# Causal mask added to the scores by TensorE, one head per group of 32 array rows, in the attention stage of an eight-core hybrid kernel

## What was changed

The GpSimd products are gone. Before the first gang, a TensorE product with an identity transposes the mask (repeated for the four heads), and VectorE turns it into `later`, bf16, which is 0 where a key may be seen and a negative 1e30 where it may not. For each diagonal corner TensorE multiplies `later` by a 32-column identity (`eye`) and accumulates the result onto the scores in PSUM, ahead of the exponential. The scores' products take as operands only the 21 rows of their own head (`rows`) and not all 128 partitions; before, `q` was zero in the rows of the other heads. `q` is therefore stored without a copy for each head, and its clearing is gone. The mask products take 32 rows of the same group. There are 18 corners a head, so 2304 mask products in all.

```diff
-        q = sb("q", [P, 2, GANG, OWN], BF16)
+        q = sb("q", [P, 2, OWN], BF16)
...
-        mask = sb("mask", [P, PICKED])
+        mask = sb("mask", [P, GANG, PICKED])
+        ident = sb("ident", [P, P])
+        eye_raw = sb("eye_raw", [P, PICKED])
+        later = sb("later", [P, P], BF16)
+        eye = sb("eye", [P, PICKED], BF16)
...
-            pool.wait_ge(mask_in, 16)
-            for gang in range(GANGS):
-                for m, unit in enumerate(UNITS):
...
-                    pool.wait_ge(probs_done, n + 1)
-                    for b0, banks, c in corners(unit):
-                        corner = probs[:, n % PROBS, b0:b0 + banks, c:c + PICKED]
-                        kept = mask[:, :].rearrange("p (o j) -> p o j", o=1).broadcast_to([P, banks, PICKED])
-                        last = pool.tensor_tensor(corner, corner, kept, ALU.mult)
-                    last.then_inc(masked, 1)
...
-            for s in range(2):
-                dve.memset(q[:, s, :, :], 0.0).then_inc(q_padded, 1)
...
+            dve.wait_ge(mask_in, 48)
+            dve.tensor_copy(eye[:, :], eye_raw[:, :]).then_inc(later_done, 1)
+            dve.wait_ge(mask_mm, 1)
+            dve.tensor_scalar(later[:, :], ps[:, 0, 0:P], 1.0, -HIDDEN_KEY, ALU.subtract, ALU.mult).then_inc(later_done, 1)
...
+            pe.wait_ge(mask_in, 48)
+            nc.tensor.matmul(ps[:, 0, 0:P], mask[:, :, :].rearrange("p i j -> p (i j)"), ident[:, :], start=True,
+                             stop=True).then_inc(mask_mm, 1)
+            pe.wait_ge(later_done, 2)
...
                             kt, q0, cols, c = BINS[u][j]
+                            rows = slice(32 * i, 32 * i + QK_ROWS)
                             last = nc.tensor.matmul(ps[:, UNIT_BANKS * (n % 2) + b, c:c + cols],
-                                                    k[:, s, kt * P:(kt + 1) * P], q[:, s, i, q0:q0 + cols],
-                                                    start=True, stop=True)
+                                                    k[rows, s, kt * P:(kt + 1) * P], q[rows, s, q0:q0 + cols],
+                                                    start=True, stop=q0 != PICKED * kt)
+                    for b, (u, i) in enumerate(UNITS[m]):
+                        if j < len(BINS[u]) and BINS[u][j][1] == PICKED * BINS[u][j][0]:
+
+                            c = BINS[u][j][3]
+                            rows = slice(32 * i, 32 * i + PICKED)
+                            last = nc.tensor.matmul(ps[:, UNIT_BANKS * (n % 2) + b, c:c + PICKED], later[rows, :],
+                                                    eye[rows, :], start=False, stop=True)
...
-                    pe.wait_ge(masked, gang * sum(MASKED) + sum(MASKED[:LAST_UNIT[u] + 1]))
```

More of the change, by code:

```diff
@@ L1724 @@
 PROBS = max(at - (GANG * u) // UNIT_BANKS for (u, _), at in zip(PIECES, SUMS_AT)) + 1
[L1727 to L1736, removed]
+HIDDEN_KEY = -1e30
 EXPERTS = 8
@@ L1774, in attention_stage @@
         y_out = [sem("y_out0"), sem("y_out1")]
-        mask_in, q_padded, k_padded, cleared = sem("mask_in"), sem("q_padded"), sem("k_padded"), sem("cleared")
-        scores_done, probs_done, masked, half_summed, y_copied = (
-            sem("scores_done"), sem("probs_done"), sem("masked"), sem("half_summed"), sem("y_copied"))
+        mask_in, k_padded, cleared = sem("mask_in"), sem("k_padded"), sem("cleared")
+        mask_mm, later_done = sem("mask_mm"), sem("later_done")
+        scores_done, probs_done, half_summed, y_copied = (
+            sem("scores_done"), sem("probs_done"), sem("half_summed"), sem("y_copied"))
         block = ctx.enter_context(nc.Block())
@@ L1784, in _ @@
         def _(sp):
-            sp.dma_start(mask[:, :], w["mask"]).then_inc(mask_in, 16)
             def load(gang):
@@ L1792, in load @@
                 else:
-                    sp.wait_ge(q_padded, gang + 1)
                     sp.wait_ge(k_padded, gang + 1)
@@ L1797, in load @@
                     head = GANG * gang + i
-                    sp.dma_start(q[32 * i:32 * i + QK_ROWS, s, i, :], qrows_dram[head]).then_inc(heads_in[s], 16)
+                    sp.dma_start(q[32 * i:32 * i + QK_ROWS, s, :], qrows_dram[head]).then_inc(heads_in[s], 16)
                     first = 32 * i + SHIFT_ROWS
@@ L1803, in load @@
                                  ).then_inc(heads_in[s], 16)
+            for dst, src in ((mask[:, :, :], w["mask"].rearrange("p (o j) -> p o j", o=1).broadcast_to([P, GANG, PICKED])),
+                             (ident[:, :], w["ident"]), (eye_raw[:, :], w["strip_sum"])):
+                sp.dma_start(dst, src).then_inc(mask_in, 16)
             load(0)
@@ L1822, in _ @@
                 pool.memset(k[:, s, :], -1.0).then_inc(k_padded, 1)
-            pool.wait_ge(mask_in, 16)
-            for gang in range(GANGS):
-                for m, unit in enumerate(UNITS):
-                    if not MASKED[m]:
-                        continue
-                    n = gang * PER + m
-                    pool.wait_ge(probs_done, n + 1)
-                    for b0, banks, c in corners(unit):
-                        corner = probs[:, n % PROBS, b0:b0 + banks, c:c + PICKED]
-                        kept = mask[:, :].rearrange("p (o j) -> p o j", o=1).broadcast_to([P, banks, PICKED])
-                        last = pool.tensor_tensor(corner, corner, kept, ALU.mult)
-                    last.then_inc(masked, 1)
         @block.scalar
@@ L1870, in _ @@
         def _(pe):
-            pe.wait_ge(q_padded, 2)
             pe.wait_ge(k_padded, 2)
             pe.wait_ge(cleared, 2)
+            pe.wait_ge(mask_in, 48)
+            nc.tensor.matmul(ps[:, 0, 0:P], mask[:, :, :].rearrange("p i j -> p (i j)"), ident[:, :], start=True,
+                             stop=True).then_inc(mask_mm, 1)
+            pe.wait_ge(later_done, 2)
             def scores(gang, m):
```

## The program it belongs to

```python
HD = 2
H = C // HD                       # 256 // 2 = 128
q = _rmsnorm(heads(q), qn_w)
k = _rmsnorm(heads(k), kn_w)
v = heads(v)
scale = np.float32(1.0 / np.sqrt(HD))
att = jnp.einsum('bhtd,bhsd->bhts', q, k) * scale
causal = jnp.tril(jnp.ones((T, T), bool))
att = jnp.where(causal, att, jnp.float32(-1e+30))
att = jax.nn.softmax(att, axis=-1)
y = jnp.einsum('bhts,bhsd->bhtd', att, v)
```

## Baseline

| What | Value |
|---|---|
| Times of three runs | 2571.75, 2576.94 and 2670.56 us, median 2576.94 us |
| Profiled execution | 2573.62 us |
| Span of the profiled execution, slowest core | 2571.9 us (cores: 2551.5 to 2571.9 us) |
| Share of the span: PE, PEld, DVE, ACT, POOL | 77%, 50%, 55%, 74%, 48% |
| First and last start of the attention's exponentials | 1570.2 and 2286.2 us |
| GpSimd products with the mask | 1152 instructions, 344.9 us busy |

### One profiled run, no edit

The page is one execution under the profiler, slowest core; times in us unless marked ns, Lnnn a source line. Parts: engine busy times, 40 slices in busy tenths (PEclk is TensorE's granted clock), DMA queues, the critical chain, the costliest instruction groups (busy, mean ns, idle before and its releaser), DMA issues. The chain is left out here.

```text
span 2571.9 us, 44688 instructions; the slowest of 8 cores (2551.5 to 2571.9 us)
## 1 busy us (share of the span) xinstructions
PE 1983.9 (77%) x17834; PEld 1294.9 (50%) x17834; DVE 1416.4 (55%) x1332; ACT 1894.8 (74%) x2745; POOL 1234.2 (48%) x1611
## 2 busy tenths in 40 slices
PE   5689644643676776666666675999999999979999
PEld 3579511322343444434444552555555555548999
DVE  5577479995888888888888482000000000024664
ACT  3675366665999999999999065999999999953211
POOL 3000015643888888899999224444444444420000
PEclk7799866555989889888998887999999999987888
DMA  3000112228434242535441422000000000010221
GB/s 103 0 13 32 64 75 110 79 97 209 104 71 109 74 110 65 137 98 130 116 117 50 145 69 89 22 21 21 23 24 23 23 23 23 23 41 33 66 67 42
DMA packets 101198, 176.48 MB, mean 69 GB/s; under 512 B 14224, under 2 KB 63784, under 8 KB 99776
## 3 DMA queue, kind: packets, MB, share of 16 engines
q1 hardware_dynamic: 100992, 173.64, 23.4%
HBM read 119.79 MB, written 52.94 MB: 67 GB/s over the span
## 5 line engine op out<-in xcount | busy, mean ns | idle before, releaser
L1230 POOL TENSOR_TENSOR s_hc<-s_h,s_crep 128x768 f32<-128x768 f32 x384 | 698.5, 1841 | 119.4 <-DVE s_h L1270 116.4
L1844 ACT ACTIVATE s_probs<-s_ps 128x1536 f32<-128x1536 f32 (+1 forms) x512 | 642.8, 1311 | 86.3 <-PE s_ps L1886 86.3
L1128 PE MATMUL s_ps<-s_ident,s_scaled 128*128 128x128 f32 x2304 | 351.2, 298 | 264.4 <-DVE s_h L1270 236.8
L1834 POOL TENSOR_TENSOR s_probs<-s_probs,s_mask 128x96 f32<-128x96 f32 (+2 forms) x1152 | 344.9, 325 | 382.0 <-ACT s_probs L1844 382.0
L1162 ACT ACTIVATE s_scaled<-s_duT,s_bT 128x256 f32<-128x256 f32 x1136 | 498.7, 519 | 9.6 <-DMA s_duT<-duT 9.6
L1270 DVE TENSOR_TENSOR_SCAN s_h<-s_decay,s_carry,s_ps 128x768 f32<-128x768 f32 x256 | 453.4, 1804 | 73.2 <-PE s_ps L1128 40.2
L1128 PEld LDWEIGHTS s_ps<-s_ident,s_scaled 128*128 128x128 f32 x2304 | 270.9, 150 | 385.8 <-DVE s_h L1270 310.1
L1886 PE MATMUL s_ps<-s_q,s_k 128*128 128x288 bf16 (+8 forms) x3456 | 393.5, 253 | 38.2 <-DMA s_k<-kparts 38.0
L1886 PEld LDWEIGHTS s_ps<-s_q,s_k 128*128 128x128 bf16 x3456 | 260.9, 98 | 293.1 <-issue 191.5
L1866 DVE COPY s_y<-s_ps 128x288 f32<-128x288 f32 x64 | 29.3, 458 | 672.8 <-PE s_ps L1904 672.8
L1904 PE MATMUL s_ps<-s_probs,vaug 128*3 128x288 f32 (+7 forms) x6912 | 390.5, 335 | 5.4 <-POOL s_probs L1834 5.3
(11 more groups left out here) (229 smaller groups left out, 2657.8 us busy)
## 6 DMA issues: line engine op xcount, KB each, us to landing
s_delta<-delta SPq DMA_DIRECT2D x96, 384.0 KB, 11.7
expert_raw<-in_W_dram SPq DMA_DIRECT2D x16, 1024.0 KB, 7.5
s_k<-kparts SPq DMA_DIRECT2D x128, 81.0 KB
u<-s_u SPq DMA_DIRECT2D x8, 1152.0 KB, 4.7
delta<-s_big SPq DMA_DIRECT2D x16, 576.0 KB, 3.0
duT<-xpad SPq DMA_DIRECT2D x16, 576.0 KB, 4.6
s_duT<-duT SPq DMA_DIRECT2D x12, 768.0 KB, 5.9
s_crep<-bc SPq DMA_DIRECT2D x96, 96.0 KB, 3.2
```

The lines of the kernel that those rows point to most:

```text
L1128: last = nc.tensor.transpose(drive(n)[:, k * P:(k + 1) * P], scaled[:, octet % 2, k, i, :, :].rearrange("p s c -> p (s c)"), ident[:, :])
L1230: pool.tensor_tensor(hc[:, n % RING, :], h[:, n % RING, :], crep[:, m, :], ALU.mult).then_inc(weighted, 1)
L1834: last = pool.tensor_tensor(corner, corner, kept, ALU.mult)
L1844: act.activation(probs[:, n % PROBS, :, 0:width], ps[:, at:at + UNIT_BANKS, 0:width], ACT.Exp, scale=HEAD_DIM ** -0.5).then_inc(probs_done, 1)
```

## Timing with the edit

New time over old: 0.9695, so faster.

The changed kernel takes 2492.43 us in the median, against 2574.45 us for the kernel before in the same comparison; the ratio is 0.9695 with a 95% interval of 0.9663 to 0.9728, about 78 us less. The two times are medians of all runs, while the ratio compares the means of the undisturbed runs alone, so it gives 78 us where the medians differ by 82. The profiled execution has a span of 2482.4 us.

The account below looks back on a forecast made before the run. TensorE and ScalarE were taken to pace each other in attention, with ScalarE's 69 us wait as the most to regain; 45 us of it counted, GpSimd and start about nothing: 2577 - 45 = 2532 us, range 2500 to 2600 us.

Parts of the forecast that it names:

- Row groups shorten the scores from 0.84 to some 0.4 us: Attention stage: scores of a unit's three heads, in three row groups and banks, overlap; nine take some 0.4 us, not 0.84.
- GpSimd's products set nothing: Attention stage: GpSimd's mask products follow ScalarE, so removing them is worth almost nothing; 5.3 us of idle time ended with GpSimd.
- the whole start as about even: Attention stage's start: clearing of q is traded for a short chain of mask load, product and conversion, about even.
- The mask products cost 46 ns each, 0.2 us a unit: TensorE in attention: 2304 added mask products, 4.5 a unit, at the narrow sums' 46 ns each, cost 0.2 us a unit.
- ScalarE's waiting, 69 us, is the most that can come back: Attention stage: ScalarE's idle time waiting for scores, 69 us over about 716 us, is the most faster scores can give back.
- 24 of the 69 us stay as waits at the narrow units: Narrow attention units: short exponentials and unchanged sums leave some of ScalarE's wait, so only 45 of 69 us come back.
- The other side of the prediction: Attention scores don't overlap, mask products add 106 us to full TensorE, about 2680 us; or lower clock; slower by over 2%: 0.14.

## Looking back

### Why the prediction was wrong on the size and right on the overlap

**The main cause.** The kernel became about 78 us faster because the score products of a unit's three heads, which took all 128 rows one after another, now stand in different groups of 32 rows and overlap. Nine of them take 0.40 us instead of 0.84, and TensorE no longer keeps ScalarE, which makes the exponentials, waiting. With that edit alone, the mask left with GpSimd, the kernel took 2482.63 us against 2561.61 us, ratio 0.9708; the full change has 0.9695. With the same 21-row operands all in one row group, at full clock, nine products took 0.83 us and ScalarE was back at its old rate. The Trainium skill, in "TensorEngine Tiling (Array Packing)", section Key Properties, says that tiles of the array operate independently and that different ones can load weights and multiply in parallel; the traces agree, by a factor of 0.84 / 0.40 = 2.1 for three heads.

**"Row groups shorten the scores from 0.84 to some 0.4 us": right.** It was read off the sums, which already overlapped in four groups of output columns.

**"GpSimd's products set nothing": right for the steady stretch, missed at the stage's start.** With the mask left out of the kernel before, the steady stretch stayed as it was (433 exponentials in 600 us), and 6 us were saved (2555.74 against 2561.61 us). At the start eight of GpSimd's products took 8.14 us beside two operations of VectorE, and TensorE waited 5.35 us. The page of the profile showed 5.3 us for just this, and the prediction put it down as almost nothing, as it put down the whole start as about even, where some 5 us came back. The Trainium skill, in "SBUF — State Buffer", section SBUF: two separate sides, says that a VectorE operation with two SBUF inputs and a GpSimd operation that reads SBUF exclude each other on a shared port. One GpSimd product stretched to 4.50 us beside VectorE's subtraction of two SBUF tensors, 4.43 us long, fits that, though no run moved the subtraction elsewhere.

**"The mask products cost 46 ns each, 0.2 us a unit": twice too much, and where it counts nothing at all.** With both kinds of product on all 128 rows, the stage was 54.1 us longer than without a mask (763.1 against 709.0 us), 23 ns for each of 2304. That kernel took 2612.47 us, 1.0187 times the one before: moving the mask alone would have been a loss. In the row groups a unit's nine scores and six masks together take 0.37 us up to the next sum, and TensorE has room besides (518 us busy in 600), so there they are free.

**"ScalarE's waiting, 69 us, is the most that can come back": wrong, and one of the two steps that failed.** The attention stage became 84.8 us shorter (716.8 to 632.0 us, from the first exponential's start to the last one's, means of the cores). ScalarE's idle time in it was 75.0 us, near the 69 us, and fell to 9.7 us, which is 65.3 us of the 84.8. The other 19.5 us came out of its busy time, which the prediction took as fixed. By the stretch from 1600 to 2200 us, 433 exponentials became 488, so one takes 1.386 us of the stage before and 1.230 us after; over 512 of them that is 80 us. Of it,

- 59 us are ScalarE's idle time: 57.3 us / 433 = 0.132 us each before, 8.5 us / 488 = 0.017 us after;
- 21 us are in its busy time: 1.253 us each before, 1.212 us after.

The remaining 5 us are the start, where GpSimd's stretched products were. The busy time is a union of records, so exponentials that follow each other without a wait overlap and count less. These are groups of exponentials, first in the kernel before, then in the changed one:

```profile
L1844 ACT ACTIVATE s_probs<-s_ps 128x1536 f32<-128x1536 f32 x325 | 451.2, 1451 | 34.7 <-PE s_ps L1886 34.7
```

```profile
L1830 ACT ACTIVATE s_probs<-s_ps 128x1536 f32<-128x1536 f32 x364 | 492.3, 1503 | 0.7
```

One lasts 1451 ns in the first and even 1503 ns in the second, but the busy time for each is 451.2 / 325 = 1.388 us and 492.3 / 364 = 1.352 us. Rows of wide exponentials (1536 columns; the narrow ones have 864) in the timelines, four and two in the kernel before and twelve in the changed one, show it as well:

```profile
1799.10 5.56 ACT L1844 ACTIVATE s_probs<-s_ps 128x1536 f32<-128x1536 f32 x4 [0.41 <-PE s_ps L1886]
1804.97 2.83 ACT L1844 ACTIVATE s_probs<-s_ps 128x1536 f32<-128x1536 f32 x2 [0.31 <-PE s_ps L1886]
...
1785.36 16.23 ACT L1830 ACTIVATE s_probs<-s_ps 128x1536 f32<-128x1536 f32 x12
```

Two in a row took 2.83 us, not 2.90. In the same 600 us of the kernel before, a wide exponential that did not wait started 1.355 us after the wide one before it (mean), and one that waited started 1.738 us after it, which is the full length of 1.453 us and a wait of 0.285 us. So a wait ends the overlap and adds its own length, and a wait of an engine that works in a pipeline costs more than its idle time. The traces have 162 waits among 433 exponentials before and 61 among 488 after; at 95 ns of overlap lost to each, an estimate, that is about 12 of the 20 us of busy time. The rest goes with a smaller change that no run explains: wide exponentials without a wait started 1.332 us apart after the change, for 1.355 us. That GpSimd's absence made the exponentials cheaper is ruled out: without it the kernel before kept 542.65 us for 433. The Trainium skill, in "ScalarE: Activation LUTs", section What ACT_TABLE_LOAD costs, gives an overlap of about 93 ns for activations back to back. The trace of the kernel before agrees, with 1450 - 1355 = 95 ns; in the changed kernel the starts give 1450 - 1332 = 118 ns by the same length.

**"24 of the 69 us stay as waits at the narrow units": wrong, and the other step that failed.** Over the whole stage 9.7 of 75.0 us are left, and between 1600 and 2200 us 8.5 us, nearly all before narrow exponentials (7.5 us; 23.1 us before the change). My reading is that TensorE's room from the wide units carries it through the four narrow ones; no run tested that. The prediction let 45 us come back and 84.8 us did: of the 40 us between them about 20 are these waits, and the other 20 are the busy time.

**The other side of the prediction.** It named scores that don't overlap, or a lower clock for a less filled array. Neither came with the change: the granted clock stayed at 1.00 from 1600 to 2200 us. A lower clock did come in another kernel. With all heads' scores in one row group of 21 rows the clock fell to 0.50 in whole stretches, and that kernel took 2729.4 us against 2571.19 us. The row groups alone have operands of 21 rows too, and there the clock stayed at 0.98 to 1.00 in every 100 us of that time, so few rows by themselves are not the cause. What exactly makes the clock fall there and not with four groups was not tested.

The sum that the traces give: 80 us from ScalarE going from 1.386 to 1.230 us for each unit, and 5 us at the start. The predicted gain was 45 us. Most of it could be read from the kernel before: there the exponentials that did not wait started 1.355 us apart for the wide ones and 0.804 us for the narrow ones, and 384 and 128 of these make 623 us. Against the stage's 716.8 us that leaves 94 us as the most that can come back; the stage became 632.0 us, with 9.7 us of waits.

### To carry to other kernels

Where two engines pace each other, find the rate of the slower one when nothing holds it up, from start to start in an unbroken row of its instructions, and compare that with its rate now; its idle time alone is too small a bound. Products with few contraction rows belong in different row groups, next to each other in the program; a second small product in such a group is then almost free as long as TensorE has room, while on the full array the same product made the kernel slower. To test a cause whose gain outruns what the other engine can use, remove it wholly, or read the engine's own timeline and not the end time.

### What was not expected of the hardware

- TensorE's granted clock moved between 0.50 and 1.00 in a stage in which its matmuls counted as busy for 100 of 100 us, when the score products took 21 rows in one row group. With the same products spread over four groups, busy for 85.44 to 86.70 of 100 us, it was 0.98 to 1.00.
- 2304 extra products of 32 columns cost 23 ns each on the full array, about a quarter of the 98 ns that the profile gives for the mean weight load alone; loads and products of neighbours overlap there too.
- Exponentials of 1536 columns a partition, back to back, start every 1.332 us in the mean, though each lasts 1.503 us in the mean. In one unbroken row of the changed kernel the lengths grow from 1.444 to 1.569 us while the starts stay 1.331 us apart, so the length of a record is not the price of an exponential.
- Two GpSimd products stretched from about 0.3 us to 1.89 and 4.50 us, each until an operation of VectorE beside it had ended.
